# A three-layer attention stack: item 0's loads, split and copies over two queues, fills on GpSimd, and a new order of the work

### What does this kernel compute?

```python
# layer 0: x, context
qh, kh, vh = split(q @ Wq.T + bq), split(k @ Wk.T + bk), split(v @ Wv.T + bv)
scores = einsum('bhqd,bhkd->bhqk', qh, kh) / sqrt(DK)
scores = where(mask == 0, -1e9, scores)
e = exp(scores - max(scores)) * mask
attn = einsum('bhqk,bhkd->bhqd', e / (sum(e) + 1e-9), vh)
x = layernorm(attn @ Wo.T + bo + residual) * ln_g + ln_b
# layer 1
h = ln(x, ln1_g, ln1_b); q, k, v = h @ sa_wq + sa_bq, h @ sa_wk + sa_bk, h @ sa_wv + sa_bv
x = x + causal_attention(rope(q * scale), rope(k), v) @ sa_wo + sa_bo
h = ln(x, ln2_g, ln2_b); q = h @ ca_wq + ca_bq; k, v = y @ ca_wk + ca_bk, y @ ca_wv + ca_bv
x = x + attention(rope(q * scale), rope(k), v) @ ca_wo + ca_bo
h = ln(x, ln3_g, ln3_b)
return x + (gelu(h @ fc1_w + fc1_b) @ fc2_w + fc2_b)
```

### Which lines change?

The first item's x is loaded from ScalarE's queue, and the first weights come without the value projection's. For item 0 VectorE makes all three parts of queries and keys itself, with keys first; the second part of the queries is written by an addition of zero. Its copies are issued by SyncE (keys, and the third part of the queries) and by ScalarE (the first two parts of the queries). The mask conversion comes after the preparation of item 0 as before, and its loads come ahead of item 0's copies. GpSimd fills the rest rows of the queries; ScalarE fills those of the self-attention keys after item 1's query split. TensorE runs 7 and 30 matmuls whose results are not used. GpSimd adds the next bias to the residual only when the normalised values are there. The preparation of item 1 passes from GpSimd to VectorE, and the order list is new throughout.

```diff
+FIRST_Q_BY = {"act": ((0,), (1,)), "sp": (2,)}
...
-W_FIRST = W_V0 + 1
+W_FIRST, W_NEXT = W_K0 + 1, W_V0 + 1
+WARM_EARLY, WARM_LATE = 7, 30
...
 def prepare(n):
 
     plain = n // B == LAYER0
+    if n == 0:
+        return [("kc0", 0, 0), ("q0", 0, 0), ("kc_parts", 0, 0), ("kc_parts", 0, 1), ("q_parts", 0, 0), ("q_parts", 0, 1),
+                ("masks", 0, 0)]
     out = [("q0" if plain else "q", n, 0), ("q_parts", n, 0), ("q_parts", n, 1)]
     if n // B == SELF:
         out += [("k", n, 0), ("k_parts", n, 0), ("k_parts", n, 1)]
     else:
         out += [("kc0" if plain else "kc", n, 0), ("kc_parts", n, 0), ("kc_parts", n, 1)]
-    return out + ([("masks", 0, 0)] if n == 0 else [])
+    return out
 
 
...
-TURNED_BY_DVE = (0, 2, 4)
+TURNED_BY_DVE = (0, 1, 2, 4)
...
 TAKES = (
-    "pppppppppvMpMMMMvMppMMMMMMpMpMpppMMMAAMAMMApAAAMMApAMMMAAMAMAMAAMppMAAMMppcAMcAcApMpMMAAAccAAMcMMAcA"
...
+    "ppppppppppMMMpMMMMpMMMMpMMMvpvMMpMAAMMAMMpAMpAApMpMAAAMMpMAAAAMAMAMpApMMcApcAcAMAMApcpMcMcAAAMMAAAAc"
...
+        first_kc, first_rest = (rot[:, 1, i * SK:(i + 1) * SK] for i in range(2))
...
+        def stack_parts(queue, dst, parts, of_query, split_to, count, done, which=range(PARTS)):
+
+            for part in which:
+                queue.wait_ge(split_to, (count - 1) * SPLIT + PART_AT[part])
+                for other in range(PARTS):
+                    c = part * PARTS + other if of_query else other * PARTS + part
+                    queue.dma_start(dst[c:STACK:BLOCKS], parts[:, part, :]).then_inc(done, 16)
+
...
             sp.dma_start(w[:, 0:W_FIRST], weights[:, 0:W_FIRST]).then_inc(first_in, 16)
-            inputs(0)
-            sp.dma_start(vec[:], vectors).then_inc(first_in, 16)
+            sp.dma_start(ctx_tr[0][:], ctx_t[0]).then_inc(ctx_in[0], 16)
+            sp.dma_start(vec[:], vectors).then_inc(vec_in, 16)
             sp.dma_start(mask_i, mask.rearrange("(t p) k -> p t k", p=P)).then_inc(masks_in, 16)
             sp.dma_start(mask_ti, mask_t).then_inc(masks_in, 16)
             inputs(1)
-            inputs(2)
-            sp.dma_start(row[:], rows.partition_broadcast(P)).then_inc(rows_in, 16)
-
...
+                if kind == "q_parts" and n == 0:
+                    if k:
+                        sp.wait_ge(q_filled, 1)
+                        stack_parts(sp, q_st[0], q16[0], True, q_split, 1, q_stacked[0], FIRST_Q_BY["sp"])
+                        sp.dma_start(w[:, W_FIRST:W_NEXT], weights[:, W_FIRST:W_NEXT]).then_inc(first_in, 16)
+                        sp.dma_start(row[:], rows.partition_broadcast(P)).then_inc(rows_in, 16)
+                        inputs(2)
+                elif kind == "q_parts":
                     if n < Q_RING:
-                        sp.wait_ge(qk_set, n + 1)
+                        sp.wait_ge(q_filled, n + 1)
...
+            def fill_q(stacked):
+                pool.memset(rest_words(stacked), 0.0).then_inc(q_filled, 1)
+                pool.wait_ge(q_filled, 1 + q_flat.index(stacked))
+
+            fill_q(q_flat[0])
...
+            fill_q(q_flat[1])
             for ring in v_st:
                 settle(pool.memset(ring[:], 0.0))
             settle(pool.memset(v_of[0][:, :, :, VAT + HD:VAT + HD + 1], 1.0))
             pool.memset(v_of[1][:, :, :, VAT + HD:VAT + HD + 1], 1.0).then_inc(v_set, 1)
             pool.wait_ge(v_set, 1)
+            fill_q(q_flat[2])
 
...
                 if kind == "hat":
 
+                    pool.wait_ge(hat_ready, n + 1)
                     add_row(b, res, NEXT_ROW[a])
 
...
+            act.dma_start(x_tr[0][:], x_t[0]).then_inc(x_t_in[0], 16)
+            act.wait_ge(fill_set, 1)
+            act.activation(fill[:, 1:2], fill[:, 0:1], ACT.Copy)
+            to_fill = list(k_flat)
 
             def fill_next():
 
-                stacked, value = to_fill.pop(0)
-                target = rest_words(stacked)
-                act.activation(target, fill[REST_ROW:P, value:value + 1].broadcast_to(list(target.shape)), ACT.Copy)\
-                    .then_inc(qk_set, 1)
-
-            later_fills = {("kc_parts", 0): 1, ("q_parts", 1): 3}
-            fill_next()
-            act.wait_ge(first_in, 32)
+                target = rest_words(to_fill.pop(0))
+                act.activation(target, fill[REST_ROW:P, 2:3].broadcast_to(list(target.shape)), ACT.Copy)\
+                    .then_inc(k_filled, 1)
+
+            act.wait_ge(vec_in, 16)
...
-                if kind.endswith("_parts"):
+                if kind == "q_parts" and n == 0:
+
+                    if k == 0:
+                        act.wait_ge(q_filled, 1)
+                    stack_parts(act, q_st[0], q16[0], True, q_split, 1, q_stacked[0], FIRST_Q_BY["act"][k])
+                elif kind.endswith("_parts") and n:
 
...
-                        for _ in range(later_fills.get((kind, n), 0)):
-                            fill_next()
+                        if kind == "q_parts" and n == 1:
+                            act.wait_ge(fill_set, 2)
+                            for _ in k_flat:
+                                fill_next()
...
+                if kind == "kc0" and n == 0:
+
+                    for to, done in ((kc16[:, 0], kc_split), (first_kc, v_out)):
+                        dve.tensor_scalar(to, src[:, 0:SK], column(V_BK0), SCALE, ALU.add, ALU.mult).then_inc(done, 1)
+                if kind == "kc_parts" and (n, k) == (0, 0):
+
+                    dve.wait_ge(v_out, V_AT[PLACE[("kc0", 0, 0)]] + 1)
+                    dve.wait_ge(kc_split, 1)
+                    for to in (first_rest, kc16[:, 1]):
+                        dve.tensor_tensor(to, first_kc, kc16[:, 0], ALU.subtract).then_inc(kc_split, 1)
+                if kind == "kc_parts" and (n, k) == (0, 1):
+
+                    dve.wait_ge(kc_split, 3)
+                    dve.tensor_tensor(kc16[:, 2], first_rest, kc16[:, 1], ALU.subtract).then_inc(kc_split, 1)
+                if kind == "q_parts" and (n, k) == (0, 0):
+
+                    dve.wait_ge(e_done, E_AT[PLACE[("q0", 0, 0)]] + 1)
+                    dve.tensor_copy(q16[0][:, 0], val[:]).then_inc(q_split, 1)
+                    dve.wait_ge(q_split, 1)
+                    dve.tensor_tensor(rot[:, 0], val[:], q16[0][:, 0], ALU.subtract).then_inc(q_split, 1)
+                    dve.wait_ge(q_split, 2)
+                    dve.tensor_tensor(q16[0][:, 1], rot[:, 0], started[:, 0:1].broadcast_to([P, S]), ALU.add).then_inc(q_split, 1)
+                if kind == "q_parts" and (n, k) == (0, 1):
+
+                    dve.wait_ge(q_split, 3)
+                    dve.tensor_tensor(q16[0][:, 2], rot[:, 0], q16[0][:, 1], ALU.subtract).then_inc(q_split, 1)
+                if kind == "kc0" and n:
 
...
+            def keep_warm(count):
+
+                for _ in range(count):
+                    pe.matmul(ps_o[:], m_all[0][:, 0, :], m_all[0][:].rearrange("p t c -> p (t c)"), start=True, stop=True)
+
+            pe.wait_ge(m_set, 1)
+            keep_warm(WARM_EARLY)
+            pe.wait_ge(first_in, 16)
 
...
-                    pe.wait_ge(inputs_in[b], 32)
+                    pe.wait_ge(x_t_in[b], 16)
                     pe.matmul(e_unit()[:, 0], w[:, W_Q0], x_tr[b][:], start=True, stop=True).then_inc(e_full, 1)
+                    if n == 0:
+                        keep_warm(WARM_LATE)
```

More of the change, by code:

```diff
@@ L184 @@
 TAKES = (
-    "pppppppppvMpMMMMvMppMMMMMMpMpMpppMMMAAMAMMApAAAMMApAMMMAAMAMAMAAMppMAAMMppcAMcAcApMpMMAAAccAAMcMMAcA"
[L186 to L192, removed]
+    "ppppppppppMMMpMMMMpMMMMpMMMvpvMMpMAAMMAMMpAMpAApMpMAAAMMpMAAAAMAMAMpApMMcApcAcAMAMApcpMcMcAAAMMAAAAc"
+    "MAMAAcMMAMpcAMcpcApAMvccpMMApAAMMpAAMAckAMAMAMMvAMAcMMAMMcMAMMpMAMMMMAMpMMApMMMMAMMMpMMMAMMMcMMMMAMp"
+    "McMMAMMMAMMMpAkMAAMMMAAMcAMAMvAMAMAMAMMcAAMAMAMcAAAAAAcAMMAMAAAAMMcAMAMAAAcMAMMAApMMMcAMMMAMAMcMpAAM"
+    "ApAcAAMMMpAMMMAMAMMMMAMMAMMApAAAAAMAAAcpAAckAAvAAcAAAAAAAAAAcMMAMMcAMAAMAMAAMMApMMAMMAMAMAMAcMMApAMM"
+    "AMAMpAMAMMpMcMAAMMAAMMMAMAMvMMpAAAAAcMMAMAAAMcMpAAMMkMMAcAMpccAAMMMpAMMAAMAAMMAMMAMAAMAMMAMAMpMAAMAA"
+    "MAMAApMMMAAMAMMAMAMAMMAAAMAMAAcMAAMAMpAAAMMpMAAMAcMAAAMMAAMMAcMAAMApAvMAcAMMAcpAMAAMAAAAApAAAAAcMAAA"
+    "AAAcpAAAAAcApAAAAMAMAMApAAAMAAMMAAMAAAAAAMMpMMAAAMMMAAMApMcAMvpcApcAMAApAvMcAMApAAAcAMAMpAMMcMAcAMpM"
+    "AvAMMpAMAAAcMMcApMAAAMpAcpMAAfAMfcMMAcAMcAMMAAAAAcMAMMcAMAAMMMAfAMMfAAAAvAAAAAAAcAAcAcAAAcAccccfcfcf"
     "f"
@@ L304, in build @@
         started = sb("started", [P, 2])
[L305 to L310, removed]
+        fill = sb("fill", [P, 3])
+        first_in, vec_in, tab_in, masks_in, rows_in, rest_in = (sem(f"{n}_in") for n in ("first", "vec", "tab", "masks", "rows", "rest"))
+        x_t_in, ctx_in, x_in = sems(B, "x_t_in"), sems(B, "ctx_in"), sems(B, "x_in")
+        q_filled, k_filled = sem("q_filled"), sem("k_filled")
+        fill_set, kc_set, m_set, masks_set = (sem(f"{n}_set") for n in ("fill", "kc", "m", "masks"))
         pool_set, idents_set, v_set = (sem(f"{n}_set") for n in ("pool", "idents", "v"))
```

(58 more changed lines are left out.)

### Where does the old version spend its time?

How to read it: one execution, slowest core, us unless ns; L and a number is a source line. 1 busy time by engine, 2 the same in 40 slices (tenths; PEclk the granted TensorE clock), 3 DMA queues, 4 the chain that set the end, 5 groups by cost and what they waited for, 6 DMA issues and landing times.

```text
span 404.6 us, 7627 instructions
## 1 busy us (share of the span) xinstructions
PE 348.0 (86%) x2784; PEld 184.6 (46%) x2800; DVE 261.7 (65%) x669; ACT 270.2 (67%) x379; POOL 167.3 (41%) x255
## 2 busy tenths in 40 slices
PE   4083999989899999988999899979889898998786
PEld 2052455644454544544445545443335456545454
DVE  3165367889999898862889788755228481832340
ACT  6792656586454568687766567678889874787342
POOL 6206003212244376767576456558638450202020
PEclk9996899999999999999999999999999999999899
DMA  6455714024121302103301212103102231000001
GB/s 201 129 172 161 257 45 126 12 77 127 42 78 47 114 3 81 37 10 116 90 29 30 93 41 80 19 6 109 23 11 81 60 115 28 26 6 27 2 8 44
DMA packets 36736, 27.94 MB, mean 69 GB/s; under 512 B 12495, under 2 KB 35727, under 8 KB 36444
## 3 DMA queue, kind: packets, MB, share of 16 engines
q1 hardware_dynamic: 36700, 27.47, 22.7%
HBM read 5.53 MB, written 1.05 MB: 16 GB/s over the span
## 4 chain that ended last, share of the span: by engine, by line
PE 58%; ACT 14%; DVE 12%; issue 5%; DMA 4%; POOL 4%; SPq 3%; DVEq 0%; ACTq 0%; POOLq 0%
PE ps_o L851 14%; PE ps_v L797 9%; PE ps_e L823 7%; DVE negm L682 7%; ACT e L584 4%; PE ps_v L884 4%; ACT rot L549 3%; PE ps_e L829 3%; PE ps_e L830 3%; PE ps_v L803 2%; PE ps_e L876 2%; PE ps_e L832 2%; SPq L415 2%; PE ps_v L865 2%; PE ps_e L759 2%
## 5 line engine op out<-in xcount | busy, mean ns | idle before, releaser
L682 DVE TENSOR_REDUCE negm<-ps_v 128x6 f32<-128x462 f32 (+5 forms) x272 | 153.8, 614 | 61.2 <-PE ps_v L797 45.5
L584 ACT ACTIVATE e<-ps_e 77x1024 f32<-77x1024 f32 (+2 forms) x192 | 147.4, 807 | 65.4 <-PE ps_e L823 34.8
L851 PE MATMUL ps_o<-e,v_st 77*32 77x512 f32 (+4 forms) x768 | 81.4, 498 | 1.9 <-ACT e L584 0.6
L509 POOL TENSOR_SCALAR_AFFINE_SELECT e<-e 128x256 f32<-128x256 f32 x128 | 51.1, 409 | 36.9 <-ACT e L584 35.5
L797 PE MATMUL ps_v<-k_flat,q_flat 96*128 96x512 bf16 (+3 forms) x256 | 59.8, 301 | 2.5 <-DMA k_flat<-k 0.8
L823 PE MATMUL ps_e<-q_flat,k_flat 128*128 128x384 bf16 (+3 forms) x240 | 48.6, 295 | 7.3 <-ACT e L584 2.5
L487 POOL TENSOR_TENSOR rstd<-var,minus_half 128x4 f32<-128x4 f32 x16 | 16.7, 1042 | 78.5 <-DVE var L638 78.2
L354 POOL TENSOR_TENSOR rot<-rot,tab 128x512 f32<-128x512 f32 (+1 forms) x28 | 27.6, 1007 | 48.2 <-ACT rot L549 48.1
L803 PE MATMUL ps_v<-causal,ident 128*128 128x128 bf16 (+2 forms) x176 | 43.0, 244 | 0.0
L797 PEld LDWEIGHTS ps_v<-k_flat,q_flat 96*128 96x128 bf16 x256 | 21.9, 97 | 33.8 <-DVE negm L682 18.8
L797 PEld LDWEIGHTS ps_v<-kc_flat,q_flat 96*128 96x128 bf16 x512 | 29.2, 103 | 16.6 <-issue 5.0
(11 more groups left out here) (105 smaller groups left out, 471.3 us busy)
## 6 DMA issues: line engine op xcount, KB each, us to landing
q_flat<-q SPq DMA_DIRECT2D x108, 128.0 KB
k_flat<-k SPq DMA_DIRECT2D x36, 128.0 KB
kc_flat<-kc SPq DMA_DIRECT2D x72, 19.2 KB
w<-in_weights SPq DMA_DIRECT2D x1, 1088.0 KB, 5.0
h_tr<-in_x_t SPq DMA_DIRECT2D x4, 256.0 KB, 3.1
resb<-in_x SPq DMA_DIRECT2D x4, 256.0 KB, 5.3
tab<-in_rope SPq DMA_DIRECT2D x1, 1024.0 KB, 8.1
out<-res SPq DMA_DIRECT2D x4, 256.0 KB, 2.3
```

What stands on the lines that cost most here:

```text
L509: pool.affine_select(out=both, in_=both, pattern=[[0, 2], [1, P]], compare_op=ALU.is_ge, fill=0.0, base=0, channel_multiplier=-1).then_inc ...
L584: act.activation(e[0:keys, place % 2, 2 * u:2 * u + 2, 0:cols], ps_e[0:keys, E_AT[at] % E_RING, :, 0:cols], ACT.Exp).then_inc(e_done, 1)
L682: dve.tensor_reduce(negm[n % RING][:, t, h:h + heads], src[:, 0:heads * keys].rearrange("p (h k) -> p h k", h=heads), AX_X, ALU.max, negat ...
L851: ins = pe.matmul(ps_o[32 * j:32 * j + 32, S - cols:S], v_st[n % RING][0:keys, at_v:at_v + 32], e[0:keys, place % 2, j, 0:cols], start=fir ...
```

### How fast was the old version?

| | |
|---|---|
| time, median of 3 runs | 406.52 us (405.43 to 408.57) |
| time of the profiled execution | 406.29 us |
| its span | 404.6 us |
| TensorE busy | 348.0 us (86%) |
| ScalarE busy | 270.2 us (67%) |
| VectorE busy | 261.7 us (65%) |
| GpSimd busy | 167.3 us (41%) |
| chain that ended last | PE 58%, ACT 14%, DVE 12%, issue 5%, DMA 4%, POOL 4%, SP's queue 3% |

### What did the forecast say?

The prediction took the first 45 us to be bound by one chain through ScalarE and the single queue, with TensorE busiest after; 406.5 - 4 (start) - 1.5 (other parts) = 401 us, range 394.5 to 407.

### What happened to the run time?

The edit cost 1.5% of the run time.

| | before | changed |
|---|---|---|
| time, median of 11 runs each | 405.93 us (403.28 to 408.58) | 412.59 us (408.15 to 414.59) |
| ratio, 95% interval | | 1.0147 (1.0117 to 1.0177) |
| span of the profiled execution | 404.6 us | 408.4 us |

The change makes the kernel slower by about 1.5%. Runs more than 1.5% above the fastest of their kernel are left out of the ratios (three of the ten with the old order put back, 412.23 to 415.28 us, are among them), and as the profiles of that kernel and of the one without the wait for the normalised values are of such runs, their spans and windows are not compared.

A forecast was written before the change was run, and what follows sets the result against it.

The forecast's parts named there:

- TensorE is the busiest engine behind the start: After the start: TensorE busy 47.99 of 50 us in one later stretch, so the 4 us should last to the end.
- its term for the order: Whole list: the new order may take as much as the 1 or 2 us that early matmuls and held bias may give.
- The start wins 4 us, the other parts 1.5: The sum for the whole kernel: 406.5 - 4 - 1.5 = 401 us.
- First scores near 16 us: Item 0's start: keys first, twelve copies on one queue in some 8 us, first scores 5 to 6 us earlier than 21.72.
- Item 1's key split comes near 25 us: Item 1's preparation: key split near 25 instead of 29.3 us, its copies and item 0's maxima 4 us earlier.
- Early matmuls and the held bias addition: Matmuls keeping TensorE busy early and bias addition held behind the normalised values: may give 1 or 2 us more.
- The rival: GpSimd's wait delays masking, new order fits worse: 16 places lose 0.5 us each, 409 us; chance of slower 0.08.

### Why was the prediction wrong?

The main cause of the slower time is the new order list. With the old list put back and all the rest of the change kept, the kernel took 1.0026 of the time before (0.9977 to 1.0075); the kernel before with only the new list took 1.0223 (1.0156 to 1.0290). The forecast was 401.0 us, 394.5 to 407; the kernel took 412.59.

- **TensorE is the busiest engine behind the start, so work shifts as a whole and 4 us last to the end; the new order may take 1 or 2 us.** This step failed, in its term for the order: the sum takes off 4 and 1.5 us and charges the order with nothing. Measured, the new list alone cost 2.2%, 9 us, and in the changed kernel its exchange was worth 1.2% (1.0147 against 1.0026), 5 us. The step treated everything behind the start as a fixed block, though the list decides which work is ready when an item changes, and the whole list of 801 steps was replaced. With the new list alone TensorE's 2784 recorded matmuls took 3.3 us more busy time, at a mean granted clock of 0.975 instead of 0.983, and it had 6.6 us more idle time. The largest hole is at 225 to 240 us, where TensorE was busy 10.48 us and in the changed kernel 10.92, against 13.61 before. A list can't be judged by the busy share of the kernel that it replaces. That work shifts as a whole under one list was right: in an execution with the same steps up to 253 us and a first exponential 3.8 us earlier, items came 3.1 to 5.5 us earlier all the way.
- **The start wins 4 us, the other parts 1.5.** This failed too, and apart from the order: with the old list and all the rest of the change the kernel took 1.0026 of the time before, where 5.5 us would have been 0.986. How it failed is in the next points.
- **Where in the list the loss is made.** Not settled. The list places the last step behind item 2's attention at 274 instead of 231 and the last query part of item 7 at 404 instead of 380, and item 7's query copies left at 205.73 us instead of 191.01, while the first half of item 5's output was copied out at the same time as before (202.96 us against 203.46). Item 5's second half was then 3.7 us behind (223.16 against 219.42), and with it item 7's key copies and, behind them in the queue, item 6's maxima. The late query copies held nothing by themselves, as item 7's first score needs the key copies, which start only when item 5's second half is out. Going back to the old list at 203 us made it worse (1.0268), which fits work put off before that point; that it is the whole cause was only argued. How much the local order in the hole costs, where scores of item 7 stand behind an exponential that waits for its maxima, was not measured by itself.
- **First scores near 16 us.** The direction was right, the size not: 18.99 in the profiled run. The key copies did start early, at 5.51 us. The three copies of the third query part stand behind all nine key copies in SyncE's queue and were issued from 11.79 to 14.58 us, as forecast; what was mis-sized is the time from there to the first score, 4.4 us instead of the 1.4 (20.28 to 21.72 us) of the kernel before. And in other executions the first scores came at 23 to 24 us, as the last section tells.
- **Item 1's key split comes near 25 us instead of 29.3, its copies start 4 us earlier, and so do the maxima.** The split came even earlier: its first part at 23.15 us, where 29.30 was the time before. The copies did not: the four residual loads, listed between item 1's query and key copies, held the queue from 23.99 to 30.04 us. Before, they took 2.37 us there and were over before the key split was ready. The copies left at 30.09 us (29.60 before) and the maxima at 36.98 (35.98 before), so in that execution the gain of the start was gone at 37 us, whatever the order behind it. The step that missed is the time of a neighbour in the same queue that the prediction does not name: only the wait in front of the copies was followed, not what the queue does meanwhile. In another execution of the same start the loads took 3.39 us, the maxima left at 32.92 us, and the gain was there. With these loads moved behind the maxima the maxima left at 34.37 us, and the time was 1.0126 (1.0061 to 1.0191), too near 1.0147 to tell them apart.
- **Early matmuls and the held bias addition may give 1 or 2 us more.** In the time nothing of it is seen. With the wait of the bias addition taken out the changed kernel took 1.0180 (1.0105 to 1.0255) of the time before. The seven unused matmuls at the very start did something: the two matmuls of 512 columns that make item 0's queries took 1.07 us behind them instead of 2.07, though in three of six profiles with this start 1.63 to 2.00. The thirty later ones did not keep the clock up to where it was wanted: the first scores started at the low level as before (0.55 us for 462 columns in both kernels, 0.38 at the high level), and the granted clock was 0.77 from 20 to 30 us and again from 30 to 45 us, where it had been 1.00 and 0.66. They were not tried alone.
- **The rival: GpSimd's wait delays the masking and the new order fits worse, 16 places at 0.5 us, 409 us.** The half on the order was what happened, with a greater price; the half on GpSimd was not. The count was off too: the held addition runs 12 times.

The Trainium skill (Trainium Kernel Development and Optimization, Key Constraints) says that transfers issued from several engines share the same 16 DMA engines, and that a second issuing engine saves only the sequencer's time. The trace agrees: ScalarE's six copies took 4.89 us beside SyncE's nine of 6.18, so 15 were issued within 6.6 us, yet from 15 to 30 us the DMA share rose from 0.49 to 0.75 and one of the residual loads took 2.03 us to issue.

### What carries over to other kernels?

Test a change of the order apart from the change that it comes with: one run with the old order and one with the new order alone told more here than any reading of the start. Give every part of the change its own term in the sum, a new order above all. When a transfer is made ready earlier, look at what stands in its queue at that time, not only at what it waited for. And when two lists are compared by a milestone of one stream, compare the preparation streams too: a list can be level in what is finished and 15 us behind in what comes next. And read more than one execution of a start: with the same steps the first exponential ran at 38.3 us in one and at 42.1 in another.

### What did the runs show of the hardware?

GpSimd's fills stop VectorE's conversions. In the profile of the kernel with the residual loads moved behind the maxima the first query part, a conversion of 128 x 512, started at 7.79 us, inside a fill that ran from 7.43 to 10.94, and took 3.43 us; in the changed kernel's own profile it started at 6.70, ahead of that fill, and took 0.43 us.
```profile
8.06 3.51 POOL L478 MEMSET q_flat<- 64x4096 f32 x1
...
8.61 0.69 DVE L703 TENSOR_TENSOR q<-rot,q 128x512 bf16<-128x512 f32 x1
9.22 2.52 DVE L727 TENSOR_SCALAR bias<-e 128x308 bf16<-128x308 int32 x1
...
11.63 3.91 POOL L496 MEMSET v_st<- 128x2064 f32 x2
11.67 2.11 DVE L728 TENSOR_SCALAR bias_t<-e 77x512 bf16<-77x512 int32 x1
```
Here both mask conversions, 0.32 and 0.42 us before, took 2.52 and 2.11 us: they ended within 0.3 us of the fills beside them, at 11.57 and 13.50 us. The subtraction with two inputs at 8.61 us kept its 0.69 us under the same fill. The Trainium skill (SBUF — State Buffer, Who interferes with whom) states that rule: copies, casts and single-input scalar operations can, where their operands allow it, take the port pair shared with GpSimd, whoever is first keeps it for the whole instruction, and an operation with two inputs is held only by a GpSimd operation that reads. The traces agree in each of the three, and in who is first: while the conversion of 6.70 us ran, GpSimd's selection beside it took 0.57 us instead of the 0.29 before. With the fills given to GpSimd, then, the start hangs on whether x's projection is there some tenths of a microsecond before the second fill. Six kernels that share this start were profiled. In three the projection's two matmuls took 1.07 to 1.17 us, the conversion started by 6.94 us and took 0.43, and the first scores came at 18.93 to 18.99 us. In the other three the projection took 1.63 to 2.00 us, the conversion started at 7.35 to 7.79 and took 3.43 to 3.85 (the one of 7.35 us is recorded 0.07 us ahead of the fill, but a selection of GpSimd's ran until 7.36), and the first scores came at 22.95 to 24.22 us. How often either happens, and what it costs over the whole kernel, was not measured.

The second surprise is the price of a crowded queue: the four residual loads took 2.37 us to issue before and 6.05 in the changed kernel, where 0.58 MB of rows and twelve copies of 128 KB had been issued in the 12 us ahead of them. It is not a fixed price: with the same transfers ahead of them they took 3.39 and 6.39 us in two other executions, and 2.11 us where they stood behind the maxima. What decides it stays open.
